# Cross-attention plus 4-bit FFN: inputs also handed over turned, and FFN passes dealt out by chunk

## The edit

The inputs are also handed over transposed (context, Wq, Wk, Wo, packed FFN weight, scales). The context's turned copy `cT` now comes by a DMA of its own per batch; the FFN weight is unpacked in its turned form, and its low part is taken on GpSimd instead of VectorE. The 16 chunks of an FFN (three matmuls each) were given out in pairs, (0, 2, 2, 4, 2, 2, 2, 2) over the eight slots; they are now given out as (0, 1, 1, 3, 3, 3, 3, 2). In slot 7 they stand ahead of `turn_k(3)` instead of behind it. `nrm`, the input of the FFN's transposes, is written with a stride-two read.

```diff
@@ PE, an iteration
-    [("qT", 3), ("cT", 0), ("kT", 2), ("kT", 3)],
-    [("qT", 4), ("cT", 1), ("kT", 4), ("kT", 5)],
+    [("qT", 3), ("kT", 2), ("kT", 3)],
+    [("qT", 4), ("kT", 4), ("kT", 5)],
...
+FFN_AT = (0, 1, 1, 3, 3, 3, 3, 2)
...
-                    for u in units_of(t, i):
-                        pe.wait_ge(w_ready, u + 1)
-                        bank = bank_for("wT", u)
-                        for c in range(4):
-                            mm = pe.transpose(bank[:, c * P:(c + 1) * P], w_f[u % 2][:, c * P:(c + 1) * P], ident[:])
...
-                    if i == 1:
-                        if q:
-                            m_part(3)
-                        if feed:
-                            ffn(0)
-                    if i == 2:
-                        if q_old:
-                            out_half(1, -1)
-                        if feed:
-                            ffn(1)
-                        if q:
-                            a_part()
...
-                    if 4 <= i <= 6:
-                        if i > 4 and keys:
-                            wait(pe, ctx_loaded, 16, t, 1, 16)
-                            turn_rows("cT", cx, (i - 5,))
...
-                    if i == 7:
-                        if q:
-                            out_half(0, 0)
-                        if keys:
-                            turn_k(3)
-                        if feed:
-                            ffn(7)
+                    if i == 1 and q:
+                        m_part(3)
+                    if i == 2 and q_old:
+                        out_half(1, -1)
+                    if i == 7 and q:
+                        out_half(0, 0)
+                    if i < 4 and feed:
+                        for p in ffn_pieces(i):
+                            ffn(p)
+                    if i == 2 and q:
+                        a_part()
+                    if i == 3 and keys:
+                        k_logit(0)
+                    if i >= 4:
+                        if feed:
+                            for p in ffn_pieces(i):
+                                ffn(p)
+                        if keys:
+                            turn_k(i - 4)
+                            if i < 7:
+                                k_logit(i - 3)
@@ SP
+            for v in range(2):
+                load_pair(sp, v)
+            sp.dma_start(cT[:], ct_d[0:N, :].rearrange("(c p) k -> p c k", p=P)).then_inc(ct_loaded, 16)
             sp.dma_start(bo_c[:], bo.rearrange("(c o) -> c o", o=1)).then_inc(small_loaded, 16)
...
+                    until(sp, m_ready, m_done)
+                    sp.dma_start(cT[:], ct_d[bass.ds(value((t + 1) * N), N), :].rearrange("(c p) k -> p c k", p=P)
+                                 ).then_inc(ct_loaded, 16)
@@ DVE and POOL, the FFN weight
-                nc.vector.tensor_tensor(wT_lo[at], bank_of(t, "wT", u)[:].rearrange("p (c k) -> p c k", c=4),
-                                        wT_hi[at], ALU.subtract).then_inc(taken["wT"], 1)
+                nc.vector.scalar_tensor_tensor(out=w_f[u % 2], in0=w_i[u % 2], scalar=-7.5, in1=w_s[u // 2 % 2],
+                                               op0=ALU.add, op1=ALU.mult).then_inc(w_ready, 1)
+                nc.gpsimd.tensor_tensor(wT_lo[w_at(u)], w_f[u % 2], wT_hi[w_at(u)], ALU.subtract).then_inc(wT_lo_done, 1)
@@ DVE
-                        nc.vector.tensor_scalar(nrm[:], xr[:], mv2[:, 0:1], rs2[:], ALU.subtract, ALU.mult
-                                                ).then_inc(xn1_done, 1)
+                        nc.vector.tensor_scalar(nrm[:].rearrange("p (k e r) -> p k e r", k=4, e=2),
+                                                xr[:].rearrange("p (k r e) -> p k e r", k=4, e=2),
+                                                mv2[:, 0:1], rs2[:], ALU.subtract, ALU.mult).then_inc(xn1_done, 1)
```

More of the change, by code:

```diff
@@ L42 @@
 NORM_MIN = 1e-12
+W_STEP = 2.0 / 15.0
 SLOTS = NC
@@ L52 @@
     [("qT", 2), ("kT", 0), ("kT", 1)],
-    [("qT", 3), ("cT", 0), ("kT", 2), ("kT", 3)],
-    [("qT", 4), ("cT", 1), ("kT", 4), ("kT", 5)],
+    [("qT", 3), ("kT", 2), ("kT", 3)],
+    [("qT", 4), ("kT", 4), ("kT", 5)],
     [("qT", 5), ("kT", 6), ("kT", 7)],
 ]
-PER = {"qT": 8, "ss": 2, "kT": 8, "cT": 2, "xT": 2, "wT": 1}
+PER = {"qT": 8, "ss": 2, "kT": 8, "xT": 2}
 UNITS = 2 * OUT // P
@@ L68, in units_of, with ffn_pieces @@
     return list(range(done, done + W_UNITS[t][i]))
+FFN_AT = (0, 1, 1, 3, 3, 3, 3, 2)
+def ffn_pieces(i):
+    done = sum(FFN_AT[:i])
+    return range(done, done + FFN_AT[i])
 def t_delay(what, n):
-    return {"qT": 0 if n < 6 else -1, "ss": -1, "kT": 1, "cT": 1, "xT": -2, "wT": 0}[what]
+    return {"qT": 0 if n < 6 else -1, "ss": -1, "kT": 1, "xT": -2}[what]
 def t_jobs(t):
@@ L78, in t_jobs, with build @@
     for i, slot in enumerate(T_ORDER):
-        here = [("wT", u) for u in units_of(t, i)] + list(slot)
-        jobs += [(w, n) for w, n in here
-                 if t is None or w == "wT" or 0 <= t + t_delay(w, n) < B]
+        jobs += [(w, n) for w, n in slot if t is None or 0 <= t + t_delay(w, n) < B]
     return jobs
-def build(nc, x, ctx_in, wq, wk, wv, wo, bo, g, w_q4, w_scale, f_bias, out):
+def build(nc, x, ctx_in, ctx_t, wq_t, wk_t, wv, wo_t, bo, g, q4_t, scale_t, f_bias, out):
     x_d = x.rearrange("b c n -> (b c) n")
@@ L88, in build @@
     out_d = out.rearrange("b c n -> (b c) n")
-    q4_d = w_q4.rearrange("(a p g) j -> a p (g j)", p=P, g=NG)
-    scale_d = w_scale.rearrange("(a p g) o -> p a (g o)", p=P, g=NG)
+    ct_d = ctx_t.rearrange("b n c -> (b n) c")
     with ExitStack() as stack:
@@ L145, in build @@
         raw = kT
[L146 to L150, removed]
+        q4_i = [xr[:, HALF * k:HALF * (k + 1)].bitcast(I32) for k in range(2)]
+        w_s = [x1b[:, HALF * k:HALF * (k + 1)] for k in range(2)]
+        w_i = [nrm[:, HALF * k:HALF * (k + 1)].bitcast(I32) for k in range(2)]
+        w_f = [nrm[:, HALF * k:HALF * (k + 1)] for k in range(2)]
         ones_f = sq[:, 0:P]
@@ L162, in build @@
         raw_loaded, small_loaded = [sem(f"raw_loaded{k}") for k in range(4)], sem("small_loaded")
[L163 to L167, removed]
+        q4_loaded, ct_loaded = [sem(f"q4_loaded{k}") for k in range(2)], sem("ct_loaded")
+        ones_set, ident_set, raw_copied = sem("ones_set"), sem("ident_set"), sem("raw_copied")
+        p_ready, p_copied, smalls_set, s_gneg = sem("p_ready"), sem("p_copied"), sem("smalls_set"), sem("s_gneg")
+        whi_set, w_bits, w_ready, wT_hi_done, wT_lo_done, w_step = sem("whi_set"), sem("w_bits"), sem("w_ready"), sem("wT_hi_done"), sem("wT_lo_done"), sem("w_step")
         q_logits, k_logits, m_ready, a_ready = sem("q_logits"), sem("k_logits"), sem("m_ready"), sem("a_ready")
@@ L229, in pipeline, with w_at, load_pair @@
                 iteration(t)
-        def load_unit(eng, u):
-            at = slice(256 * (u % 2), 256 * (u % 2) + 256)
-            eng.dma_start(q4_i[u % 4], q4_d[u // 2, :, at]).then_inc(q4_loaded[u % 4], 16)
+        def w_at(u):
+            k, half, odd = u // 4, u // 2 % 2, u % 2
+            return (slice(None), 2 * k + odd, slice(half * HALF, (half + 1) * HALF))
+        def load_pair(eng, v):
+            k, o = v // 2, slice(v % 2 * HALF, (v % 2 + 1) * HALF)
+            eng.dma_start(q4_i[v % 2], q4_t[k * P:(k + 1) * P, o]).then_inc(q4_loaded[v % 2], 16)
+            for gg in range(4):
+                eng.dma_start(w_s[v % 2][32 * gg:32 * (gg + 1), :],
+                              scale_t[4 * k + gg:4 * k + gg + 1, o].to_broadcast([32, HALF])).then_inc(q4_loaded[v % 2], 16)
         def three_passes(pe, dst, w_hi, w_lo, m_hi, m_lo, start, stop):
@@ L244, in _ @@
         def _(sp):
-            for k, w in ((1, wk), (3, wo), (0, wq), (2, wv)):
-                if k == 3:
+            sp.dma_start(cx[:], c_d[0:P, :]).then_inc(ctx_loaded, 16)
+            for k, w in ((1, wk_t), (0, wq_t), (2, wv), (3, wo_t)):
+                if k < 2:
                     sp.dma_start(raw[:, k, :], w).then_inc(raw_loaded[k], 16)
@@ L250, in _ @@
                                  w.rearrange("(j p) c -> p j c", p=P)).then_inc(raw_loaded[k], 16)
-            sp.dma_start(cx[:], c_d[0:P, :]).then_inc(ctx_loaded, 16)
-            sp.dma_start(w_s, scale_d).then_inc(small_loaded, 16)
+            sp.dma_start(xa[:], x_d[0:P, :]).then_inc(x_loaded, 16)
+            for v in range(2):
+                load_pair(sp, v)
+            sp.dma_start(cT[:], ct_d[0:N, :].rearrange("(c p) k -> p c k", p=P)).then_inc(ct_loaded, 16)
             sp.dma_start(bo_c[:], bo.rearrange("(c o) -> c o", o=1)).then_inc(small_loaded, 16)
@@ L255, in _ @@
             sp.dma_start(bias_bc[:], f_bias.rearrange("(a n) -> a n", a=1).to_broadcast([P, OUT])).then_inc(small_loaded, 16)
-            sp.dma_start(xa[:], x_d[0:P, :]).then_inc(x_loaded, 16)
-            for u in range(4):
-                load_unit(sp, u)
             def iteration(t):
@@ L265, in iteration @@
```

(171 more changed lines are left out.)

## What the kernel has to compute

```python
# x, ctx: (32, 128, 1024); heads 8 of 64; FFN weight 1024 x 1024, 4 bits, groups of 64
def xattn(q, ctx):                               # q = layernorm(x) over the last axis
    qh, kh, vh = project(q, Wq), project(ctx, Wk), project(ctx, Wv)
    qh = softmax(qh, axis=-2) * 64 ** -0.5       # over the 64 of a head
    kh = softmax(kh, axis=-1)                    # over the 1024 positions
    context = einsum("bhdn,bhen->bhde", kh, vh)
    out = project(einsum("bhde,bhdn->bhen", context, qh), Wo) + bo
    return out / max(norm(out, axis=1), 1e-12) * g * sqrt(128)
def ffn(x):
    w = dequantize_4bit(weight_q4, weight_scale) # q / 15 * 2 * scale - scale
    return einsum("bsi,oi->bso", x, w) + bias
x = x + xattn(layernorm(x), ctx)
return x + ffn(layernorm(x))
```

## The kernel as it stood

| what | value |
|---|---|
| time, median of 3 | 1574.07 us |
| time of the profiled execution | 1574.48 us |
| its span | 1572.8 us |
| busy PE / DVE / ACT / POOL | 1502.0 / 1276.2 / 1043.2 / 828.1 us |
| busy PE between 800 and 1480 us | 675.51 of 680 us, granted clock 1.00 |
| busy PE between 0 and 135 us | 21.65 of 40, 30.93 of 45, 39.84 of 50 us |
| start of M of two neighbouring batches | 885.22 and 931.34 us |
| start of one FFN matmul to the next, 128x512 | 0.23 us |

### Profiler output for the unedited kernel

One profiled execution on the slowest core, in us unless ns is written; L12 is line 12 of the kernel. 1 busy time (PEld: TensorE's weight loads), 2 busy tenths in 40 slices (PEclk: granted clock), 3 DMA queues, 4 the chain that ended last, 5 costly groups with the idle time before them and its releaser, 6 DMA issues.

```text
span 1572.8 us, 24679 instructions
## 1 busy us (share of the span) xinstructions
PE 1502.0 (96%) x7644; PEld 1136.6 (72%) x7644; DVE 1276.2 (81%) x2125; ACT 1043.2 (66%) x1686; POOL 828.1 (53%) x689
## 2 busy tenths in 40 slices
PE   5688999999999999999999999999999999999987
PEld 4456777777777777777777777777777777777765
DVE  6768888888888888888888888888888888888873
ACT  4357776666777666777666677766667776666752
POOL 3444555565455555555555555555554555565440
PEclk9999999999999999999999999999999999999999
DMA  4110011111111111111111111111111011111001
GB/s 115 34 40 28 28 55 40 53 53 40 45 35 53 40 53 53 40 40 40 53 40 53 53 40 40 40 53 40 53 53 40 27 53 41 53 53 44 23 27 41
DMA packets 23958, 71.13 MB, mean 45 GB/s; under 512 B 3712, under 2 KB 7296, under 8 KB 23936
## 3 DMA queue, kind: packets, MB, share of 16 engines
q1 hardware_dynamic: 22208, 69.28, 12.8%
q10 hardware_dynamic: 1728, 1.57, 0.4%
HBM read 54.07 MB, written 16.78 MB: 45 GB/s over the span
## 4 chain that ended last, share of the span: by engine, by line
PE 78%; DVE 8%; ACT 5%; POOL 4%; issue 4%; DMA 1%; SPq 0%; POOLq 0%; DVEq 0%
PE ob L396 12%; PE tb L349 6%; PE tb L340 6%; PE yb L236 6%; PE yb L238 6%; PE yb L237 6%; PE kl L236 3%; PE kl L238 3%; PE kl L237 3%; PE ob L238 3%; PE ob L236 3%; PE ql L238 3%; PE ql L236 3%; PE ql L237 3%; PE ob L237 3%
## 5 line engine op out<-in xcount | busy, mean ns | idle before, releaser
L878 POOL TENSOR_TENSOR qs<-qs,q_rz 128x512 f32<-128x512 f32 x256 | 267.8, 1046 | 392.6 <-DVE q_rz L722 391.9
L536 ACT ACTIVATE qs<-qs 128x512 f32<-128x512 f32 x256 | 162.7, 635 | 226.1 <-DVE qs L712 225.5
L531 ACT CAST qT_hi<-tb 128x512 fp32r<-128x512 f32 x256 | 150.7, 589 | 155.9 <-PE tb L340 155.9
L396 PE MATMUL ob<-kT,cT 128*128 128x512 f32 x512 | 240.3, 593 | 0.8 <-ACT o L565 0.8
L236 PE MATMUL yb<-wT_hi,xT_hi 128*128 128x512 f32 x504 | 219.8, 436 | 1.3 <-DVE x1b L752 0.8
L238 PE MATMUL yb<-wT_hi,xT_lo 128*128 128x512 f32 x504 | 200.3, 397 | 0.0
L237 PE MATMUL yb<-wT_lo,xT_hi 128*128 128x512 f32 x504 | 198.7, 394 | 0.0
L732 DVE TENSOR_REDUCE k_nmax<-kl 128x1 f32<-128x1024 f32 x128 | 155.8, 1217 | 44.3 <-PE kl L238 44.3
L712 DVE TENSOR_TENSOR qs<-ql,q_max 128x512 f32<-128x512 f32 x256 | 176.3, 689 | 0.0
L727 DVE TENSOR_TENSOR qT_lo<-tb,qT_hi 128x512 fp32r<-128x512 f32 x256 | 171.4, 670 | 3.9 <-ACT qT_hi L531 3.9
L718 DVE TENSOR_REDUCE q_rz<-qs 128x8 f32<-128x512 f32 x256 | 172.1, 672 | 2.8 <-ACT qs L536 2.7
(11 more groups left out here) (113 smaller groups left out, 3395.0 us busy)
## 6 DMA issues: line engine op xcount, KB each, us to landing
cx<-in_ctx_dram SPq DMA_DIRECT2D x32, 512.0 KB, 3.3
xa<-in_x_dram SPq DMA_DIRECT2D x32, 512.0 KB, 3.3
xr<-in_x_dram SPq DMA_DIRECT2D x32, 512.0 KB, 3.3
out_dram<-x1b SPq DMA_DIRECT2D x32, 512.0 KB, 2.6
xr<-in_L_ffn_weight_q_dram ACTq DMA_DIRECT2D x12, 128.0 KB, 2.1
bias_bc<-in_L_ffn_bias_dram SPq DMA_DIRECT2D x1, 512.0 KB, 4.9
xr<-in_L_ffn_weight_q_dram SPq DMA_DIRECT2D x4, 128.0 KB, 5.7
kT<-in_L_xattn_Wk_dram SPq DMA_DIRECT2D x1, 256.0 KB, 3.0
```

The lines of the kernel that those rows point to most:

```text
L396: mm = pe.matmul(ob[:], cT[:, c, :], kT[:, c, :], start=(c == 0), stop=(c == NC - 1))
L536: nc.scalar.activation(qs[:, i % 4, :], qs[:, i % 4, :], ACT.Exp).then_inc(q_exp, 1)
L878: nc.gpsimd.tensor_tensor(v, v, q_rz[:, i % 4, :].unsqueeze(2).to_broadcast([P, HEADS, DH]), ALU.mult).then_inc(q_scaled, 1)
```

## Timing with the edit

The kernel now needs 3.1% more time.

The changed kernel takes 1622.45 us (median of 4 runs, 1620.32 to 1627.45) against 1573.85 us (1573.49 to 1574.18): slower, ratio 1.031 (95% interval 1.029 to 1.034), 48.6 us more. The profiled execution took 1622.79 us, its span is 1621.0 us.

What follows compares the result with a forecast made beforehand. TensorE was taken to bound the steady iterations. Transposes -27, M's wait +32, the squares' wait +20 and start-up -8 summed to +17 us, so 1591 us, 8 times in 10 between 1566 and 1606.

Steps and rivals of the forecast that it cites:

- The direction: Whole kernel: slower by over 0.2% at chance 0.73, within 0.2% at 0.07, faster by over 0.2% at 0.20.
- Taking eight cT transposes off TensorE: Steady iterations: two groups of four transposes, 0.44 us each on the chain, gain 0.88 us an iteration, about 27 us.
- Work taken off TensorE is time gained: Steady iterations: TensorE, busy 675.51 of 680 us, bounds the kernel, so work removed gains time and new waits lose it.
- Slot 7's chunks ahead of the last key transposes: From turn_k(3) to M: TensorE takes 1.9 us, copies and o 3.0; wait near 1.1 us, some 32 us lost.
- The second squares' wait for sq_lo: Second half of the squares: one FFN chunk less in slot 2, the 0.29 us wait grows 0.7, some 20 us lost.
- Start-up gains 8 us net: Before the steady iterations: 11 to 15 us gained by faster slots, some 5 lost by late constants, net about 8 gained.
- The unpacking of the FFN weight: Iteration 0: from 6.9 us a unit to an estimated 5 to 5.5 us a slot, 11 to 15 us gained.
- The late small loads: Start-up: small constants, for which VectorE waits, stand at the end of a longer load list, some 5 us lost.

## Looking back

### Why the prediction was wrong

The main cause of the slowdown is the new dealing of the FFN chunks: with it undone and all the rest of the change kept, the kernel took 1577.45 us instead of 1622.45, 45 of the 48.6 us; with the dealing alone, the kernel of before took 1645.75 us instead of 1573.9. Four chunks moved out of stretches whose length ScalarE, VectorE, GpSimd and a load set, into the stretch in which TensorE is saturated. There they cost about 0.7 us each; where they came from, TensorE waits instead. With only slot 7's two chunks put back behind the last key transposes the kernel took 33.9 us less, with only the other two put back 13.6 us less.

The direction was forecast, but 1591 us was too low: 1622.45 us lies above the range of 1566 to 1606. Step by step, with M for the product of context and softmaxed k, o for ScalarE's scaled attention output, and sq_lo for GpSimd's low part of the squares:

- *Taking eight cT transposes off TensorE gains 0.88 us an iteration, 27 us.* This held with the new dealing: there the kernel without turned inputs needs 48.45 us an iteration and the one with them 47.50. But it held only there. With the old dealing the gain is nothing (46.12 against 46.13 us), because two groups of key transposes then wait for their exponentials and start 0.91 us later in all. "Work taken off TensorE is time gained" was too simple: some of that work covered a path of other engines.
- *Slot 7's chunks ahead of the last key transposes make M wait 1.1 us for o, 32 us.* Right: M started 3.01 us after the last key transposes, where 3.0 was reckoned, and with these two chunks put back alone, an iteration fell by 1.10 us (47.50 to 46.40), the kernel by 33.9 us.
- *The second squares' wait for sq_lo grows by 0.7 us, 20 us.* This step failed: it grew by 1.4 us (0.29 to 1.69), 41 us over 29 iterations. The prediction counted only slot 2's chunk and took the attention output as the start of the path to the squares. There were two paths of almost the same length: before, ScalarE's square started at 946.05 us, right behind its exponential of slot 2, when the attention output had just been written (TensorE started the next matmul at 945.83).

  ```profile
  945.51 0.63 ACT L536 ACTIVATE qs<-qs 128x512 f32<-128x512 f32 x1 [2.29 <-DVE qs L712]
  946.05 0.67 ACT L558 ACTIVATE sq<-ob,bo_c 128x512 f32<-128x512 f32 x1
  ```

  Taking slot 1's chunk too made TensorE earlier by another 0.7 us, while the second path (x load 3.3 us, its statistics on VectorE, q subtraction, exponential, square) stayed. With the statistics of the loaded x moved one slot later, out of this path, the wait fell to 1.0 us, which is the growth of 0.7 us that was forecast, and the kernel to 1598.8 us. The Trainium skill, Perfetto Trace Analysis, section Tensor Engine Instruction (MATMUL, LD_WEIGHTS), states that ScalarE, VectorE and GpSimd are strict FIFO; the trace agrees: the square started at 929.17 us, right behind the exponential, although its own input was there about 0.8 us earlier.
- *Start-up gains 8 us net.* This step failed too: when ScalarE copies the third M the changed kernel is 2.2 us behind (159.66 against 157.50 us). The unpacking of the FFN weight was to go from 6.9 to 5 or 5.5 us a unit, an estimate with no run behind it, and gain 11 to 15 us. GpSimd's low part of the weight, for the units of iteration 0, starts at 53.09 us for the first and at 99.29 us for the eighth: 6.60 us a unit, 2.2 us gained over the seven steps. What sets this pace was not tested. The late small loads cost more than the 5 us: with them first, the copy of the first M came 7.0 us earlier and that of the third 8.7 us (151.00 us). Against the kernel before, the rest of the start-up then saves 6.5 us (151.00 against 157.50 us).
- *Not in the sum:* four iterations in which the granted clock fell to half after the 1.7 us wait of TensorE, 4 x 1.6 = 6.4 us.

The terms as measured (transposes, M, squares, start-up, clock), -27.5 + 31.9 + 40.6 + 2.2 + 6.4 = 53.6 us, are 5 us more than the 48.6 measured, as the first three are not quite additive: they make +1.55 us an iteration, the kernel shows +1.37. The size missed by 31 us: about 20 from the squares' wait, 10 from the start-up, 6 from the clock, less those 5.

### What to carry to other kernels

Cut a saturated iteration at the points where TensorE waits or just does not wait for another engine, and ask of each stretch who sets its length: matmuls put into a stretch that TensorE sets cost their full time, and matmuls taken out of a stretch that another chain sets turn into a wait. A wait of near zero in the trace before is a warning, as two paths may have the same length there; here the second one was not the one that the trace named as releaser. Work that is removed may have been the cover of another path, so look at what follows it on the same engine before its time is booked as gain.

### What the runs showed of the hardware

With a wait of TensorE of 1.7 us in each iteration its granted clock fell now and then: in four of the 29 iterations behind the third M of the changed kernel, in three with the new dealing and the inputs of before, in one with slot 7's chunks put back. With the wait at 1.0 us or less it fell in none of them. The Trainium skill, TensorE: Matmul & The Clock Gate, section What's actually happening, names two levels, 1.2 and 2.4 GHz, and activity as what releases the throttle; the trace agrees on the two levels, as matmuls that start 0.23 us apart at full clock started 0.42 to 0.43 us apart soon after the wait.

GpSimd's instructions held up VectorE's in the start-up. The unpacking of one unit of the FFN weight (L661) took 2.26 us beside GpSimd's `c_lo`, and 0.42 us with GpSimd idle. VectorE of the changed kernel:

```profile
18.49 2.26 DVE L661 TENSOR_SCALAR nrm<-xr 128x512 int32<-128x512 int32 x1
...
34.69 0.42 DVE L661 TENSOR_SCALAR nrm<-xr 128x512 int32<-128x512 int32 x1
```

and GpSimd of the changed kernel:

```profile
18.12 2.34 POOL L888 TENSOR_TENSOR c_lo<-cx,c_hi 128x1024 fp32r<-128x1024 f32 x1 [16.60 <-ACT c_hi L599]
...
32.17 2.50 POOL L842 TENSOR_TENSOR wT_lo<-nrm,wT_hi 128x512 fp32r<-128x512 f32 x2 [1.06 <-ACT wT_hi L566]
```

The Trainium skill, SBUF — State Buffer, section SBUF: two separate sides, calls the port pair that the two share an exclusive lock, held for the whole instruction; the trace agrees, as the first of the two ran on until `c_lo` was done (20.46 us) and ended at 20.75 us. The stride-two read of the FFN's input on VectorE cost nothing: 814 ns before and after for 128x1024 float32.
